# Unit-matrix products of TensorE in nine places where it waits, in a fused two-layer decoder kernel

**Profile.** The page is one execution under the profiler, slowest core; times in us unless marked ns, Lnnn a source line. Parts: engine busy times, 40 slices in busy tenths (PEclk is TensorE's granted clock), DMA queues, the critical chain, the costliest instruction groups (busy, mean ns, idle before and its releaser), DMA issues.

```text
span 632.2 us, 12249 instructions
## 1 busy us (share of the span) xinstructions
PE 556.9 (88%) x5085; PEld 449.9 (71%) x5088; DVE 394.0 (62%) x746; ACT 243.2 (38%) x450; POOL 111.8 (18%) x128
## 2 busy tenths in 40 slices
PE   3869998976949999798888899999999999999798
PEld 3858854634828778688786777878777878768586
DVE  5375556575576837375364576685959597986542
ACT  3101134444132212113131375474847485765100
POOL 3203000006103165204024230011420030000000
PEclk9956589889786999896999799999999999999799
DMA  6688000201510213201002211002220022121000
GB/s 205 173 228 173 5 1 4 85 1 27 190 51 1 67 51 120 71 13 54 23 18 76 62 40 49 27 27 79 76 85 26 26 92 93 39 80 32 19 34 33
DMA packets 19237, 40.38 MB, mean 64 GB/s; under 512 B 4128, under 2 KB 10432, under 8 KB 18928
## 3 DMA queue, kind: packets, MB, share of 16 engines
q0 software_dynamic: 5760, 22.10, 10.6%
q1 hardware_dynamic: 11504, 13.84, 8.0%
q10 hardware_dynamic: 1920, 3.67, 2.4%
HBM read 31.81 MB, written 3.18 MB: 55 GB/s over the span
## 4 chain that ended last, share of the span: by engine, by line
PE 66%; DVE 13%; DMA 7%; issue 6%; ACT 6%; POOL 2%; SPq 0%; ACTq 0%; DVEq 0%; POOLq 0%
PE psA L408 11%; PE psA L409 10%; PE psA L410 10%; PE psA L428 3%; DVE small L1037 2%; DVE PTR L1044 2%; PE psB L468 2%; PE psA L443 2%; PE psA L722 2%; PE psB L453 2%; PE psB L456 2%; PE psB L454 2%; PE psA L723 2%; PE psA L724 2%; PE psA L425 2%
## 5 line engine op out<-in xcount | busy, mean ns | idle before, releaser
L1044 DVE TENSOR_TENSOR PTR<-PTS,PTR 128x512 fp32r<-128x512 f32 x96 | 69.2, 721 | 13.7 <-ACT PTS L969 13.0
L1037 DVE TENSOR_REDUCE small<-psA 128x1 f32<-128x384 f32 x128 | 66.1, 542 | 5.5 <-PE psA L443 5.1
L968 ACT ACTIVATE PTR<-psA 128x512 fp32r<-128x512 f32 x96 | 57.5, 599 | 27.9 <-PE psA L724 27.1
L408 PE MATMUL psA<-HH,WH 128*128 128x256 f32 (+1 forms) x176 | 54.1, 307 | 3.7 <-DVE HL L1044 3.7
L969 ACT ACTIVATE PTS<-psA 128x512 f32<-128x512 f32 x96 | 57.2, 596 | 0.0
L409 PE MATMUL psA<-HL,WH 128*128 128x256 f32 (+1 forms) x176 | 53.0, 301 | 0.0
L410 PE MATMUL psA<-HH,WL 128*128 128x256 f32 (+1 forms) x176 | 53.0, 301 | 0.0
L1044 DVE TENSOR_TENSOR STK<-psA,STK 128x512 fp32r<-128x512 f32 (+1 forms) x28 | 15.5, 558 | 53.0 <-ACT STK L950 30.2
L1473 POOL TENSOR_TENSOR WL<-stage,WH 128x384 fp32r<-128x384 f32 (+1 forms) x18 | 22.8, 1270 | 129.8 <-ACT WH L849 129.8
L1015 DVE TENSOR_REDUCE EARLY<-psA 128x2 f32<-128x512 f32 (+1 forms) x48 | 32.0, 689 | 18.9 <-PE psA L428 18.9
L1479 POOL TENSOR_TENSOR WL<-stage,WH 128x512 fp32r<-128x512 f32 (+1 forms) x29 | 35.6, 1255 | 44.2 <-ACT WH L832 44.2
(11 more groups left out here) (293 smaller groups left out, 1396.7 us busy)
## 6 DMA issues: line engine op xcount, KB each, us to landing
stage<-in_wxq POOLq DMA_DIRECT2D x4, 768.0 KB, 5.1
stage<-in_wxo POOLq DMA_DIRECT2D x4, 768.0 KB, 5.1
H<-scratch SPq DMA_DIRECT2D x12, 192.0 KB, 2.7
stage<-in_ctxn POOLq DMA_DIRECT2D x2, 1024.0 KB, 7.3
STK<-scratch ACTq DMA_DIRECT2D x4, 512.0 KB, 7.9
STK<-scratch SPq DMA_DIRECT2D x4, 512.0 KB, 9.7
stage<-in_ctxt POOLq DMA_DIRECT2D x2, 1024.0 KB, 5.6
STK<-STK SPq DMA_DIRECT2D x30, 64.0 KB, 2.0
```

Source lines behind the costliest of these rows:

```text
L408: pe.matmul(o, sh, mh, start=first, stop=False)
L968: act.activation(high4(s), place[("t4", kv, b, s)][:, :], ACT.Exp, scale=SX_SCALE).then_inc(*ev("h4", kv, b, s))
L1037: dve.tensor_reduce(small[:, n:n + 1], place[("s4", kv, b, n)][:, 0:384], AX, ALU.max).then_inc(*ev("m4", kv, b, n))
L1044: dve.tensor_tensor(out=o, in0=t, in1=plain(high), op=ALU.subtract).then_inc(*ev(*key))
```

**Timings so far.**

- median of 3 runs: 637.76 us (633.9 to 638.66)
- profiled execution: 634.02 us, span 632.2 us
- mean granted TensorE clock: 0.916
- TensorE busy: 556.9 us, 88% of the span
- VectorE, ScalarE, GpSimd busy: 62%, 38%, 18%
- chain that ended last: TensorE 66%, VectorE 13%, DMA 7%, issue 6%, ScalarE 6%

**Task.**

```python
x = x + _L0_attn_ref(_layernorm(x), wq, wk, wv, wo)          # 32 heads, one key/value head, causal
x = x + _L0_xattn_ref(_layernorm(x), ctx_4096, scales)       # both rounded to 256 levels, then one matmul
x = x + _L0_ffn_ref(_layernorm(x), W_base, b_base, W_router, A, B)   # base + 2 of 8 low-rank experts
x = x + _L1_attn_ref(_layernorm(x), wq, bq, wk, bk, wv, bv)  # attention between the 32 heads of a token
x = x + _L1_xattn_ref(_layernorm(x), ctx_4096, Wq, Wk, Wv, Wo)  # 16 query heads, 4 key/value heads of 96
x = x + _L1_ffn_ref(_layernorm(x), W_org, lora_down, lora_up, lora_keys, Wq)  # base + 8 experts, softmax gates
return x
```

**Patch.** A new step, `("fill", count)`, stands in nine places of the list. Only TensorE acts on it: it takes the next bank of ringA and multiplies the 128 x 128 float32 unit matrix with itself, `count` times, into the first 128 columns of that bank. Nothing reads the bank. The counts add up to 116. No other engine's program is changed.

```diff
+                if what == "fill":
+                    count, = k
+                    t = bank(pe, ringA, "fill")
+                    for _ in range(count):
+                        pe.matmul(t[:, 0:P], ident[:, :], ident[:, :], start=True, stop=True)
-                if what == "turn":
+                elif what == "turn":
```

The places, as steps of the list (`...` stands for unchanged steps):

```diff
+ ... ("q0", 1, 1), ("fill", 25), ("smax0", 0, 0, 4), ...
+ ... ("ctxq", 1), ("fill", 6), ("att0", 1, None, 0, 2), ...
+ ... ("att0", 1, None, 4, 5), ("fill", 12), ("turn", 1, 0), ...
+ ... ("w", "wexpb"), ("fill", 18), ("last0", 1), ("ffn0g", 0), ...
+ ... ("norm", 1, 1), ("fill", 7), ("turn", 1, 1), ...
+ ... ("norm", 2, 1), ("fill", 22), ("turn", 2, 1), ("norm", 3, 0), ("fill", 5), ("ffn0g", 1), ...
+    if n == 0:
+        SCHEDULE += [("fill", 7)]        # before the first ("mrow4", ...)
+ ... ("mix1", 0), ("dn", 0), ("fill", 14), ("out4", *now, 0), ...
```

More of the change, by code:

```diff
@@ L65 @@
 SCHEDULE = [("norm", 0, 0), ("w", "wq0"), ("turn", 0, 0), ("norm", 0, 1), ("w", "wkv0"),
[1 row of a table removed]
[1 row of a table added]
             ("smax0", 0, 8, 16), ("kv0", 1), ("smax0", 0, 4, 8), ("w", "wo0"), ("smax0", 0, 16, 24), ("mrow0", 0),
[1 row of a table removed]
[1 row of a table added]
             ("quant", 0), ("norm", 2, 0), ("att0", 1, None, 5, 7), ("turn", 2, 0), ("w", "wbase"), ("att0", 1, None, 7, 9),
[2 rows of a table removed]
+            ("w", "wexp"), ("w", "wexpb"), ("fill", 18), ("last0", 1), ("ffn0g", 0), ("w", "wq1"), ("out0", 1), ("ffn0y", 0), ("norm", 1, 1), ("fill", 7), ("turn", 1, 1),
+            ("ffn0b", 0), ("quant", 1), ("norm", 2, 1), ("fill", 22), ("turn", 2, 1), ("norm", 3, 0), ("fill", 5), ("ffn0g", 1), ("turn", 3, 0), ("w", "wv1"), ("ffn0y", 1), ("ffn0b", 1),
             ("p1", 0, 0, 0), ("p1", 0, 0, 1), ("norm", 3, 1), ("w", "wk1"), ("p1", 0, 2, 0), ("p1", 0, 2, 1), ("turn", 3, 1), ("v1t", 0), ("p1", 0, 1, 0), ("p1", 0, 1, 1),
@@ L154 @@
         SCHEDULE += [("norm", 5, 0)]
-SCHEDULE += [("ffn1a", 0, 0), ("ffn1a", 0, 1), ("nrm4", *now, 1), ("low4", *now, 1), ("pack4", *now)] + [("wlow", "worg", j) for j in range(4)] + [("w", "worg"), ("mix1", 0), ("dn", 0),
+SCHEDULE += [("ffn1a", 0, 0), ("ffn1a", 0, 1), ("nrm4", *now, 1), ("low4", *now, 1), ("pack4", *now)] + [("wlow", "worg", j) for j in range(4)] + [("w", "worg"), ("mix1", 0), ("dn", 0), ("fill", 14),
              ("out4", *now, 0), ("out4", *now, 1), ("norm", 5, 1), ("scale", 5, 1), ("ffn1b", 0, 0), ("turn", 5, 1), ("tlow", 5, 1, 0), ("tlow", 5, 1, 1), ("ffn1b", 0, 1),
```

**Effect.** The edit saved 3.7% of the run time.

The kernel with the fills takes 612.67 us (611.21 to 615.73), before 637.92 us: ratio 0.9626, interval 0.9589 to 0.9663. The profiled execution has a span of 611.1 us, 21.1 us less than before, and a mean granted clock of 0.958 against 0.916. At clock c a span S holds 2(1-c)S at half clock if only the two levels occur: some 106 us before and 51 us after.

A forecast was written before the change was run, and what follows sets the result against it. TensorE at half clock behind waits was taken to bound the kernel (66% of the chain). Gains of 4.5, 5, 5.5 and 3 us made 18, less losses to VectorE and ScalarE 16: 622 us, 8 times in 10 between 612 and 632.

The forecast's parts named there:

- The products lie inside the waits: At the nine fills: about 0.2 us per product, 25 taking 5 us of 6.93 us; nearly all 23 us off the path.
- The feared way to the other side: At the fills: a product costs 0.4 us, overruns its gaps by some 12 us, time about 638 us; no separate chance given.
- The two stretches in which TensorE alone set the pace: 155 to 165 us and 186 to 199 us, TensorE full at clock 0.50: full clock gives back about 4.5 and 5 us.
- The short stretches: Behind 109, 135, 350 and 591 us, 3 to 6 us each at half clock: together about 5.5 us back.
- The first softmax: The long stretch, 33 to 84 us: doubtful, VectorE's maxima next in line; 3 us of at most 11 counted.

**Why the prediction was right, and low in size.**

**The main cause is TensorE's clock.** 622 us were forecast (612 to 632), 16 us below 638 us; 612.7 us were measured, 25.2 us below. Behind a wait of several microseconds the granted clock of TensorE was at 0.50 (1.2 GHz) while the engine was busy without a break, and behind products done inside the waits it was mostly at 1.00 (2.4 GHz). Taking the banks without doing the products left the clock at 0.916 and gave 633.1 us; with the products it is 0.958 and 612.7 us. The half-clock time, 2(1-c)S for mean clock c and span S, is in the median of each kernel's executions 111 us before, 106 us with the banks alone (3.2 us gained), 96 us with only the 25 products ahead of the first softmax, the first fill (10.8 us), 70 us with all but these (13.7 us), 51 us with all (25.2 us). Eight transposes take 1.98 us at 0.50 and 1.03 us at 1.00, so a stretch gives back at most about half of its half-clock time. All fills gained 25.2 us for 60 us of half clock avoided, all but the first 13.7 us for 41 us: 0.42 and 0.33.

The clock is not all of it. The first fill alone gained 10.8 us for 15 us, more than half; two of its four executions took 627.6 and 628.1 us at clocks of 0.915 and 0.918, while the kernel before had 0.906 to 0.917 and took 634.7 to 638.1 us. A part of that gain is the order of the banks, told below (1.4 us with one bank taken, 2.2 us with all fills); the rest is not located.

The Trainium skill, in "TensorE: Matmul & The Clock Gate", Part 1, says that the slow state is the default and that activity releases it. The two levels in these traces agree; that activity suffices does not hold throughout: in the first softmax TensorE was busy without a break from 60 to 78 us at 0.50.

**"The products lie inside the waits": right, at 0.23 us each.** The estimate was 0.2 us, set between the 0.13 us of a float32 transpose at full clock and its 0.25 us at half. A transpose stands as one instruction in the trace, a product as two, which nothing in the estimate allowed for; that it came so near is luck. 25 products took 5.74 us of a wait that had been 6.93 us, and 18 took 4.29 us of 4.73 us. Of all nine places only the seven products in layer 1 filled more than their wait: the clock fell to 0.50 as they began, they took 3.19 us against a wait of 2.1 us, and the stretch around them gained just 0.25 us. The feared way to the other side, products of 0.4 us whose overrun of 12 us takes back the gain and leads to 638 us, adds up to 634 us by its own terms, 12 of 16 us. An overrun was seen when every count was doubled: 628.8 us, 16.2 us back, at a clock of 0.965. A higher clock is not yet a shorter time.

**The two stretches in which TensorE alone set the pace: sized right.** For the one behind 155 us 4.5 us were forecast, and it went from 18.92 us to 14.65 us, 4.3 us; for the one behind 186 us 5 us, and it went from 30.86 us to 25.92 us, 4.9 us. That TensorE sets the pace there was argued from its 66% of the chain, which is the share over the whole span; what shows it is the stretch itself, 18.88 us busy of 18.92 us in the one and 28.45 of 30.86 us in the other.

**The short stretches: too high.** 5.5 us were forecast behind four shorter waits; the traces show 0.9, 0.0, 0.25 and 2.0 us, 3.1 us in all. Even the 0.9 us, from 24.12 to 23.25 us, is not shown to be those six products' own: with the first fill alone, without them, the same stretch took 22.54 us. In the one with 0.0 us the chain of the kernel after runs from one layer norm to the next mainly over VectorE, and 11.71 us stand there before, after and with the banks alone: TensorE's clock did not set it.

**The first softmax: the term that was mis-sized most.** It was given 3 us of at most 11, since the clock had been seen to fall there with TensorE busy (but for some 0.8 us near 62 us). It did fall again, at 48 us, and the two traces show 4.6 us. But without the 25 products, all others in place, the kernel takes 622.5 us, so they are worth 9.9 us, and alone they gave 10.8 us. Two parts of the gap can be named. In the trace of the kernel before the clock happened to be full for some three microseconds near 50 us, as it was with the banks alone; in the third execution without the first fill, with the same products up to there, it was at 0.50 throughout, and the softmax ended 2.6 us later, 7.2 us behind the kernel with all fills. So the size read from one trace is in part a matter of chance. The trace of before is also one of that kernel's shortest executions: it took 634.02 us, while the median is 637.92 us, so the two traces differ by 21.1 us and the medians by 25.2 us. The other part comes behind 200 us, as told below: between the traces with and without the first fill, all others in place, 3.5 us lie from 207 to 314 us and 0.8 us right behind.

**A gain that the prediction did not count.** Between 216 and 345 us of the trace before, from the same layer norm to the same projection, no product had been added, and yet the stretch became 3.9 us shorter. Busy time by stretch (length, busy us of TensorE, its weight loads, VectorE, ScalarE and GpSimd, granted clock, DMA share, GB/s), before:

```profile
215.90:344.60 128.70, 112.25 (x2496) 96.90 (x2495) 68.91 (x128) 29.63 (x47) 41.41 (x40) 0.95 0.18 52
```

and after:

```profile
200.78:325.62 124.84, 113.59 (x2496) 98.47 (x2495) 67.80 (x126) 29.50 (x47) 39.48 (x40) 0.93 0.19 54
```

It is the same 2496 matmuls at a slightly lower clock; what shrank is TensorE's idle time, 128.70 - 112.25 = 16.5 us before and 11.3 us after. The waits of TensorE there (line, releaser: us in total, times, longest), before:

```profile
PE psB L662 <- issue: 6.4, 5, 2.3
PE psA L490 <- DVE H L1127: 2.4, 1, 2.4
```

and the same two lines after, the first in two parts:

```profile
PE psB L669 <- issue: 1.8, 1, 1.8
...
PE psA L497 <- DVE H L1134: 0.6, 1, 0.6
PE psA L669 <- issue: 0.2, 1, 0.2
```

2.2 of the 3.9 us lie at the end of the stretch, from its last layer norm to the projection, and come from the order of the banks. Here the clock is 1.00 in every kernel. Before, with the banks alone, and after:

```profile
320.91:344.60 23.69, 19.37 (x128) 17.63 (x127) 10.26 (x27) 6.87 (x13) 10.63 (x7) 1.00 0.19 52
322.64:344.13 21.49, 18.85 (x129) 17.52 (x127) 9.35 (x25) 6.87 (x13) 8.89 (x7) 1.00 0.21 58
304.13:325.62 21.49, 18.86 (x128) 17.51 (x127) 9.34 (x25) 6.86 (x13) 8.75 (x7) 1.00 0.21 57
```

Before, two groups of matmuls wait there for VectorE to read out the bank that comes next in the ring; with the banks taken, products or not, neither waits:

```profile
338.23 0.41 PE L408 MATMUL psA<-WH,HH 128*128 128x384 f32 x1 [1.02 <-DVE STK L1044]
344.60 0.41 PE L408 MATMUL psA<-WH,HH 128*128 128x384 f32 x1 [1.05 <-DVE small L1037]
```

Seven fills stand ahead of this piece. With one bank taken ahead (the first fill alone) it takes 22.25 us, and with six, in a ring of five again a shift by one, 22.29 us; with seven 21.49 us, and 21.47 us when the counts are doubled. So a fill acts not only by its products: its bank moves every later tile of the ring, and the prediction put that at nothing.

The other 1.7 us lie ahead of it, in the attention: 105.0 us before, 103.4 us after. That is less than the six traces scatter there, 102.4 to 106.8 us. Ahead of the many small products TensorE waited 6.4 us for nothing that the profile shows, and 2.0 us after, but 3.4 us of such waits came up at other lines; with the banks alone the first of these was 8.0 us, with the first fill alone 1.8 us, with all but the first 6.4 us, with doubled counts 7.0 us, at the highest mean clock of all. One wait for VectorE's normalised rows went from 2.4 us to 0.6 us. What moved these waits was not tried and stays open.

**What to carry to other kernels.**

Where TensorE bounds the stages and its clock is at half behind waits, idle-time products can pay: price them by the measured product (here 0.23 us), keep them under the measured wait, and expect less than half of the half-clock time back (here some 0.4), only where TensorE sets the pace. More of them is worse: of some 21 us of products beyond the waits, 16.2 us came onto the path. A filler that takes a buffer of a ring also moves every later tile in it: run it once with the buffers taken and nothing done. One trace of a kernel whose clock varies is a poor base for a term; compare it with the median before its stretches are counted.

**What the runs showed of the hardware that was not expected.**

The same instructions got different clocks in different executions: near 50 us full for some three microseconds in the kernel before, 0.50 throughout in the kernel without the first fill, 2.6 us apart at the end of the stage. The kernel with the first fill alone took 622.1 to 628.1 us over four executions, at mean clocks from 0.934 down to 0.915. And a busy TensorE can lose the clock and not regain it: with the fill ahead of it, the first softmax started at 1.00, fell at 48 us without a wait, and stayed at 0.50 until 79 us, though TensorE sat idle for only 0.8 us of that time.
